# A two-layer graph kernel on eight cores: phases of four node tiles, and a fold on VectorE ahead of GpSimd's left sum

## Chip, cores, metric

One Trainium2 chip, all eight NeuronCores. Each core computes the same program on inputs rolled so that its own 512 output rows come first; the cores exchange nothing. The metric is the device time of the slowest core in microseconds (us), the median of the runs. Engine names in the profile: PE is TensorE (PEld its weight loads), DVE VectorE, ACT ScalarE, POOL GpSimd, SP SyncE, whose queue issues every DMA here. GpSimd's `L955` is line 955 of the kernel, and so on.

## What is computed

N = 4096 nodes with 256 channels, and a dense 4096 x 4096 float32 adjacency matrix A that holds about 0.1% nonzeros plus the diagonal. Cut to what matters:

```python
deg = sum(adj, axis=1); dinv = (deg + 1.0) ** (-0.5)
aug = dinv[:, None] * (adj + eye(n)) * dinv[None, :]
x = layernorm(x + relu(aug @ x @ weight))           # first layer, all 4096 nodes
# second layer, on this core's 512 rows:
h = x @ W_sa; e = where(adj != 0, exp(-leaky_relu(s_left + s_right, 0.01)), 0)
x_a = e / (sum(e, axis=1) + 1e-5) @ h
x_b = adj @ (x @ W_gcnb) + b_gcnb
attn_a, attn_b = sigmoid(concat(adj @ x, x) @ Wa.T + ba), sigmoid(concat(adj @ x, x) @ Wb.T + bb)
return layernorm(x + sigmoid(attn_a * x_a + attn_b * x_b))
```

Every core computes the first layer for all nodes, since its second layer needs all of them. So it reads all of A, 67 MB in blocks, and most of it a second time in rows.

## The kernel before

**Tiles, chunks, units.** The 4096 nodes are 32 node tiles of 128 (the contraction) and 8 chunks of 512 result nodes. The first layer's product is a sum over node tiles for each chunk. `agg[:, chunk, half, :]` in SBUF keeps it, for the two halves of the 256 channels. `Y = x @ weight` is made on TensorE in batches of up to four tiles (units of kind Y) and stored in `nodes`. A unit of kind L is a chunk `i` with a group of two or four tiles: one block of A^T, 128 x (count x 512), is loaded to `raw`. ScalarE rounds it to `part_hi` (L832), VectorE forms the rest `part_lo` (L585), and TensorE runs three matmuls of 512 columns for each tile and each half (hi x hi, hi x lo, lo x hi; L482): 12 of them a tile pair, 24 a unit of four tiles. When a phase's units of a chunk are done, VectorE adds the two PSUM banks to `agg` (`keep`, L597 and L599), two units later in its own order (`keep_upto(u.n - 2)`).

**Phases.** The stationary operand is Y scaled by `dinv`, and `dinv` of a node tile needs its full degree. So the work runs in phases (L40): a phase is a range of node tiles, and in it all 8 chunks are taken. Before the change there are 11 phases: eight of two tiles, two of four, and the last of eight, in which the second layer (units A and E) is woven in.

**Degrees.** A tile's degree is put together of two parts. Columns from the phase's own first tile on (all columns for the first four tiles) are loaded as row pieces of up to 1024 columns and summed by ScalarE (`row_sum`, L817), through four buffers. The columns ahead of them come from the blocks that passed earlier: for a summed unit (`summed(k, i)`), GpSimd adds the block's tiles into `deg_left[:, chunk]` (`left_sum`, L945 to L959, L955 in the profile), with a drain behind each addition. TensorE adds `deg_left` up over the partitions with a column of ones (`left_degrees`, L494) and VectorE adds the parts (`degrees`, L614 and L618).

**The turn from phase k to k+1.** VectorE forms the degrees at the unit that lies `AHEAD` from the phase's end; GpSimd takes their power -0.5 (`roots`, L964) one unit later, ahead of that unit's left sum but behind the left sums of all units before it. ScalarE makes `sta_hi` of each tile (L839) behind its pass over the phase's last unit, and VectorE makes `sta_lo` (L625) behind its subtraction of the last unit and ahead of the next keep. The last unit's matmuls need the bank which that keep frees.

**Order and buffers.** Each engine runs its program in order. Within a phase, chunks that the next phase's degrees need come first, then the other summed ones, then the rest (`chunk_order`, L64). On GpSimd the diagonal of the following unit is added (L942) ahead of the current unit's left sum. `raw` has six places of two tiles, so six small blocks or three of four tiles; `part_hi` and `part_lo` have as many. SyncE issues a block when the block that held its place has been subtracted (L382) and, if summed, left-summed (L384); the row pieces of the next phase stand between the blocks in the same queue (`phase_steps`), each waiting for the row sum four pieces before it (L364).

**The start.** Weights and the first eight tiles of x are loaded, Y of the first four phases (`EARLY_Y`) is made, and all row pieces of phase 0 are summed. Then the first block's matmuls can run.

## Time and profile before

| | |
|---|---|
| runs | 594.54, 595.36, 595.71 us; median 595.36 us |
| profiled execution, span of the slowest core (core 1) | 593.8 us |
| spans of the eight cores | 585.3 to 593.8 us |
| median span and clock of cores 0 to 3, and 4 to 7 | 590.3 us at 0.953; 590.8 us at 0.952 |
| TensorE matmul busy | 515.7 us, 87% |
| VectorE | 472.5 us, 80% |
| ScalarE | 328.9 us, 55% |
| GpSimd | 329.0 us, 55% |
| DMA | 124.37 MB, mean 209 GB/s |

The profile gives the span from the first to the last instruction. What lies around it isn't in the profile: the median of the runs is 1.6 us above the profiled span. Durations are those of one execution. A busy share is the mean over all stages, and the stages of this kernel have different limits, so the strips in 40 slices and windows cut at the phases say more than the totals. Matmuls overlap: one of 512 columns lasts 0.39 us in the records while the next begins 0.23 us after it, so lengths of TensorE's work are read from start to start. Behind a wait, "<-" names what ended it.

### The profile page before, as it was taken

How to read it: one execution, taken by the hardware profiler on the slowest of the kernel's cores; microseconds unless marked ns; L12 is line 12 of the kernel's file. 1: busy time of each engine (PE TensorE's matmuls, PEld its weight loads, DVE VectorE, ACT ScalarE, POOL GpSimd, SP SyncE). 2: the span in 40 equal slices, each digit the busy share in tenths (PEclk: the TensorE clock that was granted, in tenths of full speed). 3: DMA queues.
4: the chain of work that ended last, by engine and by line, in shares of the span. 5: the costliest groups of instructions: out<-in, count | busy, mean ns of one | idle time of the engine just before them, and what ended most of it. 6: DMA issues, size and time to landing. Idle time of an engine off the chain costs nothing.

```text
span 593.8 us, 6725 instructions; the slowest of 8 cores (585.3 to 593.8 us)
## 1 busy us (share of the span) xinstructions
PE 515.7 (87%) x2282; PEld 421.3 (71%) x2282; DVE 472.5 (80%) x613; ACT 328.9 (55%) x443; POOL 329.0 (55%) x243
## 2 busy tenths in 40 slices
PE   4269898887989899979999999998998698969894
PEld 3246676776878687858888888886886486857673
DVE  3137999896989999896686475699899989798955
ACT  3556736655665846635545663465744474737611
POOL 0114999899999966555237020353355636557581
PEclk9678898899999999989999999999898899989998
DMA  7999997999999999956893977951514433220000
GB/s 224 222 298 329 291 318 186 297 317 309 255 287 321 319 283 288 285 190 208 274 309 151 330 284 230 323 173 71 214 33 179 116 141 110 103 72 1 0 1 36
DMA packets 30098, 124.37 MB, mean 209 GB/s; under 512 B 3824, under 2 KB 5104, under 8 KB 24432
## 3 DMA queue, kind: packets, MB, share of 16 engines
q1 hardware_dynamic: 30064, 123.95, 66.0%
q8 instruction: 18, 0.29, 0.2%
q14 instruction: 16, 0.13, 0.1%
HBM read 123.41 MB, written 0.52 MB: 209 GB/s over the span
## 4 chain that ended last, share of the span: by engine, by line
POOLq 31%; PE 23%; issue 15%; DVE 14%; POOL 6%; DMA 6%; DVEq 2%; ACT 2%; SPq 0%; ACTq 0%
PE bank_l L482 13%; POOLq L957 12%; POOLq L959 12%; PE bank_a L482 7%; DVE part_lo L585 5%; POOLq L997 5%; DMA pieces<-in_rows 4%; DVE product L649 3%; POOL deg_left L972 2%; DMA raw<-in_blocks 2%; DVE nodes L639 2%; DVE agg L599 2%; POOL dinv L964 2%; PE bank_e L510 1%; POOLq L999 1%
## 5 line engine op out<-in xcount | busy, mean ns | idle before, releaser
L585 DVE TENSOR_TENSOR part_lo<-raw,part_hi 128x1024 fp32r<-128x1024 f32 (+1 forms) x104 | 185.9, 1788 | 54.7 <-ACT part_hi L832 54.2
L832 ACT ACTIVATE part_hi<-raw 128x1024 fp32r<-128x1024 f32 (+1 forms) x104 | 143.6, 1387 | 122.6 <-POOL raw L942 39.1
L955 POOL TENSOR_TENSOR deg_left<-deg_left,raw 128x512 f32<-128x512 f32 (+1 forms) x100 | 177.3, 1773 | 20.6 <-DMA raw<-in_blocks 6.7
L482 PE MATMUL bank_l<-part_hi,sta_hi 128*128 128x512 f32 x288 | 119.4, 415 | 31.8 <-ACT sta_hi L839 11.7
L482 PE MATMUL bank_a<-part_hi,sta_hi 128*128 128x512 f32 x272 | 111.5, 410 | 27.6 <-DVE agg L599 12.8
L482 PE MATMUL bank_l<-part_lo,sta_hi 128*128 128x512 f32 x288 | 116.3, 405 | 0.0
L482 PE MATMUL bank_l<-part_hi,sta_lo 128*128 128x512 f32 x288 | 116.1, 404 | 0.0
L482 PE MATMUL bank_a<-part_hi,sta_lo 128*128 128x512 f32 x272 | 109.6, 403 | 0.0
L482 PE MATMUL bank_a<-part_lo,sta_hi 128*128 128x512 f32 x272 | 109.1, 401 | 0.0
L817 ACT ACTIVATE pieces<-pieces 128x1024 f32<-128x1024 f32 (+3 forms) x80 | 77.7, 971 | 31.7 <-DMA pieces<-in_rows 30.9
L482 PEld LDWEIGHTS bank_l<-part_hi,sta_hi 128*128 128x128 f32 x288 | 56.7, 197 | 47.6 <-DVE part_lo L585 20.6
L482 PEld LDWEIGHTS bank_a<-part_hi,sta_hi 128*128 128x128 f32 x272 | 53.3, 196 | 44.3 <-issue 28.1
L995 POOL TENSOR_TENSOR deg_left<-deg_left,pieces 128x512 f32<-128x512 f32 x31 | 58.8, 1897 | 23.8 <-DVE pieces L675 19.9
L972 POOL TENSOR_TENSOR deg_left<-deg_left,nodes 128x256 f32<-128x256 f32 x32 | 28.0, 906 | 73.1 <-ACT deg_left L856 72.9
L482 PEld LDWEIGHTS bank_l<-part_hi,sta_lo 128*128 128x128 f32 x288 | 56.7, 197 | 12.8
L482 PEld LDWEIGHTS bank_l<-part_lo,sta_hi 128*128 128x128 f32 x288 | 57.1, 198 | 11.8 <-DVE part_lo L585 0.2
L599 DVE TENSOR_TENSOR agg<-bank_l,agg 128x512 f32<-128x512 f32 x84 | 54.5, 681 | 8.6 <-PE bank_l L482 7.6
L482 PEld LDWEIGHTS bank_a<-part_lo,sta_hi 128*128 128x128 f32 x272 | 53.5, 197 | 10.9
L482 PEld LDWEIGHTS bank_a<-part_hi,sta_lo 128*128 128x128 f32 x272 | 52.8, 194 | 11.6
L964 POOL TENSOR_TENSOR dinv<-degp,half 128x2 f32<-128x2 f32 (+2 forms) x11 | 15.4, 1404 | 71.5 <-DVE degp L618 43.3
L599 DVE TENSOR_TENSOR agg<-bank_a,agg 128x512 f32<-128x512 f32 x74 | 47.8, 680 | 3.3 <-PE bank_a L482 3.2
L625 DVE SCALAR_TENSOR_TENSOR sta_lo<-nodes,dinv,sta_hi 128x256 fp32r<-128x256 f32 x32 | 32.4, 1065 | 4.0 <-ACT sta_hi L839 4.0
(108 smaller groups left out, 641.9 us busy)
## 6 DMA issues: line engine op xcount, KB each, us to landing
pieces<-in_rows SPq DMA_DIRECT2D x66, 512.0 KB, 9.8
raw<-in_blocks SPq DMA_DIRECT2D x64, 512.0 KB, 10.0
raw<-in_blocks SPq DMA_DIRECT2D x32, 1024.0 KB, 7.3
raw<-in_own SPq DMA_DIRECT2D x8, 1024.0 KB, 5.0
pieces<-in_rows SPq DMA_DIRECT2D x8, 256.0 KB, 10.6
nodes<-in_xt SPq DMA_DIRECT2D x4, 512.0 KB, 9.6
nodes<-in_x SPq DMA_DIRECT2D x2, 1024.0 KB, 9.4
nodes<-in_x SPq DMA_DIRECT2D x1, 2048.0 KB, 15.2
```

Source lines behind the costliest of these rows:

```text
L482: ins = pe.matmul(banks[h][:], sta[:, s, h * P:(h + 1) * P], mov[:, cols], start=first and n == 0, stop=last and n == len(order) - 1)
L585: dve.tensor_tensor(part(part_lo, u), source(u), part(part_hi, u).bitcast(F32), ALU.subtract).then_inc(lo_ready, 1)
L599: dve.tensor_tensor(agg[:, u.i, h, :], banks[h][:], agg[:, u.i, h, :], ALU.add).then_inc(kept[h], 1)
L625: ins = dve.scalar_tensor_tensor(out=sta_lo[:, t % STA, :], in0=nodes[:, t, :], scalar=dinv[:, t:t + 1], in1=sta_hi[:, t % STA, :].bitcast ...
L817: act.activation(piece, piece, ACT.Copy, accum_out=deg_parts[:, st, w:w + 1]).then_inc(row_done, 1)
L832: act.activation(part(part_hi, u), source(u), ACT.Copy).then_inc(hi_ready, 1)
L955: ins = pool.tensor_tensor(to, p, q, ALU.add)
L957: pool.drain()
L959: pool.drain()
L972: pool.tensor_tensor(val[:, r, :], val[:, r, :], nodes[:, RT * c + r, :], ALU.add).then_inc(added, 1)
L995: ins = pool.tensor_tensor(e_sum, e_sum, e, ALU.add)
L997: pool.drain()
```

## The change

All phases but the last get four node tiles, so there are seven phases instead of eleven. `FIRST_SUMMED`, the buffers and the last phase stay. The tables that go with the phases are rewritten: Y of the first two phases is made ahead (`EARLY_Y` 2, the same eight tiles), the loads of xt follow the new phases, the constants are loaded at the end of phase 2 (`SETUP` 3), and `AHEAD` is 2: degrees are formed at the last unit but one of a phase, and the roots at the last one. Row pieces are spread over all units of a phase but two.

For a summed unit VectorE, behind its subtraction and a drain, adds the raw block's second tile into its first (`fold`). GpSimd's left sum waits for that fold, and adds tiles 0, 2 and 3 to `deg_left`: three additions, or two in phase 0, where the first of them adds two raw tiles. As every phase begins at a chunk's border, the left sum is always over whole tiles. The whole diff:

```diff
--- before.py
+++ after.py
@@ -37,7 +37,7 @@
 EPS = 1e-5
 SLOPE = 0.01
 
-PHASES = [(0, 2), (2, 4), (4, 6), (6, 8), (8, 10), (10, 12), (12, 14), (14, 16), (16, 20), (20, 24), (24, 32)]
+PHASES = [(0, 4), (4, 8), (8, 12), (12, 16), (16, 20), (20, 24), (24, 32)]
 LAST = len(PHASES) - 1
 FIRST_SUMMED = 1
 LAG = 3
@@ -81,14 +81,14 @@
 
 
 
-EARLY_Y = 4
-
-XT_LOADS = [(0, 2, -2), (2, 8, -1), (8, 12, 3), (12, 16, 5), (16, 20, 6), (20, 24, 8), (24, 32, 9)]
-SETUP = 6
+EARLY_Y = 2
+
+XT_LOADS = [(0, 4, -2), (4, 8, -1), (8, 12, 0), (12, 16, 1), (16, 20, 2), (20, 24, 3), (24, 32, 4)]
+SETUP = 3
 
 X_LOADS = [(0, 8, 0), (8, 24, 3), (24, 32, 6)]
 
-AHEAD = 3
+AHEAD = 2
 
 BATCHES = [(k, t, min(t + RT, PHASES[k][1])) for k in range(LAST + 1) for t in range(*PHASES[k], RT)]
 
@@ -306,7 +306,7 @@
         deg_ready = sem("deg_ready")
         dinv_ready = sem("dinv_ready")
         stahi_ready, sta_ready = sem("stahi_ready"), sem("sta_ready")
-        diagonal_done, sums_done = sem("diagonal_done"), sem("sums_done")
+        diagonal_done, folded, sums_done = sem("diagonal_done"), sem("folded"), sem("sums_done")
         hi_ready, lo_ready, unit_used = sem("hi_ready"), sem("lo_ready"), sem("unit_used")
         sums_ready = sem("sums_ready")
         kept = [sem("kept0"), sem("kept1")]
@@ -346,7 +346,7 @@
             if u.kind == "L":
                 return {"l": bank_l, "a": bank_a, "e": bank_e}[u.bank]
             if u.kind == "Y" and u.n < START[0]:
-                return [(bank_e + bank_t)[u.n]]
+                return [bank_e, bank_t][u.n]
             return bank_a if u.kind == "A" else bank_e
 
         def sta_slot(u, t):
@@ -584,6 +584,10 @@
                 dve.wait_ge(hi_ready, u.n + 1)
                 dve.tensor_tensor(part(part_lo, u), source(u), part(part_hi, u).bitcast(F32), ALU.subtract).then_inc(lo_ready, 1)
 
+            def fold(u):
+                first = raw_block(u)[:, 0:CHUNK]
+                dve.tensor_tensor(first, first, raw_block(u)[:, CHUNK:2 * CHUNK], ALU.add).then_inc(folded, 1)
+
             def keep(u):
                 banks = banks_of(u)
                 if u.result % CHUNKS == 0:
@@ -685,8 +689,10 @@
                 low(u)
             for u in UNITS[:START[0]]:
                 dve.wait_ge(unit_used, u.n + 1)
-                dve.tensor_copy(nodes[:, u.tiles[0]:u.tiles[1], :].rearrange("p t d -> p (t d)"),
-                                banks_of(u)[0][:, 0:u.width]).then_inc(y_kept, 1)
+                t0, t1 = u.tiles
+                for j in range(0, t1 - t0, 2):
+                    ins = dve.tensor_copy(nodes[:, t0 + j:t0 + j + 2, :].rearrange("p t d -> p (t d)"), banks_of(u)[j // 2][:])
+                ins.then_inc(y_kept, 1)
             degrees(0)
             low(UNITS[START[0]])
             stationary_low(0)
@@ -695,6 +701,9 @@
                 for u in units:
                     if u.n > START[0]:
                         low(u)
+                    if u.summed:
+                        dve.drain()
+                        fold(u)
                     if u.n == START[k + 1] - 1:
                         stationary_low(k + 1)
                     keep_upto(u.n - 2)
@@ -943,12 +952,11 @@
                 ins.then_inc(diagonal_done, 1)
 
             def left_sum(u):
-                raw_loaded(pool, u)
-                first = max(0, PHASES[u.k][1] - RT * u.i) * P
-                to = deg_left[:, u.i - FIRST_SUMMED, first:]
-                tile = [raw_block(u)[:, t * CHUNK + first:(t + 1) * CHUNK] for t in range(u.count)]
+                pool.wait_ge(folded, u.sums)
+                to = deg_left[:, u.i - FIRST_SUMMED, :]
+                tile = [raw_block(u)[:, t * CHUNK:(t + 1) * CHUNK] for t in (0, 2, 3)]
                 if u.k == 0:
-                    terms = [(tile[0], tile[1])] + [(to, b) for b in tile[2:]]
+                    terms = [(tile[0], tile[1]), (to, tile[2])]
                 else:
                     terms = [(to, b) for b in tile]
                 for n, (p, q) in enumerate(terms):
```

## Rows read from the trace of the kernel before

**Rows 1.** The page: busy times; tenths busy in 40 slices of 14.8 us

```profile
PE 515.7 (87%) x2282; PEld 421.3 (71%) x2282; DVE 472.5 (80%) x613; ACT 328.9 (55%) x443; POOL 329.0 (55%) x243
...
DVE  3137999896989999896686475699899989798955
...
POOL 0114999899999966555237020353355636557581
```

**Rows 2.** Windows: stretch; PE, PEld, DVE, ACT, POOL busy (instructions); clock; DMA share, GB/s

```profile
30.30:95.40 65.10, 53.90 (x197) 41.64 (x198) 49.63 (x57) 39.38 (x58) 42.64 (x32) 0.87 0.92 284
95.40:151.50 56.10, 48.80 (x213) 39.38 (x212) 46.69 (x58) 34.05 (x52) 50.46 (x33) 0.97 0.95 295
151.50:203.10 51.60, 47.86 (x226) 39.60 (x224) 48.43 (x62) 32.70 (x52) 47.72 (x30) 1.00 0.98 296
203.10:260.70 57.60, 53.06 (x249) 44.16 (x250) 53.81 (x63) 34.66 (x53) 39.01 (x25) 0.97 0.91 274
260.70:308.30 47.60, 47.60 (x226) 39.75 (x225) 37.22 (x32) 25.98 (x31) 17.84 (x13) 1.00 0.81 254
308.30:360.70 52.40, 51.63 (x257) 43.53 (x256) 33.19 (x37) 27.43 (x32) 14.54 (x9) 1.00 0.68 246
```

**Rows 3.** The chain: start, length, what; one unit of four tiles on TensorE

```profile
355.44 5.44 PE bank_a L482 x24
```

**Rows 4.** Groups by line and form: count, busy us, mean ns, idle before

```profile
L955 POOL TENSOR_TENSOR deg_left<-deg_left,raw 128x512 f32<-128x512 f32 x94 | 172.1, 1831 | 19.7 <-DMA raw<-in_blocks 6.7 <-issue 5.6
...
L585 DVE TENSOR_TENSOR part_lo<-raw,part_hi 128x2048 fp32r<-128x2048 f32 x40 | 94.1, 2355 | 27.9 <-ACT part_hi L832 27.6
...
L599 DVE TENSOR_TENSOR agg<-bank_l,agg 128x512 f32<-128x512 f32 x84 | 54.5, 681 | 8.6 <-PE bank_l L482 7.6
...
L839 ACT ACTIVATE sta_hi<-nodes,dinv 128x256 fp32r<-128x256 f32 x32 | 13.9, 499 | 11.1 <-POOL dinv L964 11.1
...
L955 POOL TENSOR_TENSOR deg_left<-raw 128x512 f32<-128x512 f32 x7 | 9.0, 1281 | 18.3 <-DMA raw<-in_blocks 18.1 <-DMA eye_sb<-in_eye 0.2
...
L585 DVE TENSOR_TENSOR part_lo<-nodes,part_hi 128x512 fp32r<-128x512 f32 x8 | 5.3, 685 | 5.4 <-ACT part_hi L832 5.3
```

**Rows 5.** Timeline at the start: start, length, engine, line [idle before <-releaser]

```profile
26.27 1.06 ACT L817 ACTIVATE pieces<-pieces 128x1024 f32<-128x1024 f32 x1 [1.25 <-DMA pieces<-in_rows]
...
30.34 1.19 PE L482 MATMUL bank_l<-part_hi,sta_hi 128*128 128x512 f32 x2 [11.73 <-ACT sta_hi L839]
...
30.89 0.87 DVE L625 SCALAR_TENSOR_TENSOR sta_lo<-nodes,dinv,sta_hi 128x256 fp32r<-128x256 f32 x2
```

**Rows 6.** Timeline and a window (as rows 2), turn to tile 16

```profile
249.93 5.79 DVE L625 SCALAR_TENSOR_TENSOR sta_lo<-nodes,dinv,sta_hi 128x256 fp32r<-128x256 f32 x4
...
256.47 0.77 PE L482 MATMUL bank_a<-part_hi,sta_hi 128*128 128x512 f32 x1 [4.12 <-DVE agg L599]
...
256.50:259.00 2.50, 2.50 (x6) 2.02 (x7) 2.50 (x2) 0.00 (x0) 2.36 (x2) 0.50 0.03 10
```

**Rows 7.** Windows of 30 us from the start, columns of rows 2

```profile
0.00:30.00 30.00, 9.95 (x48) 9.45 (x48) 7.08 (x15) 15.07 (x25) 2.15 (x6) 0.84 0.86 224
30.00:60.00 30.00, 23.49 (x77) 17.45 (x78) 16.57 (x21) 18.26 (x27) 10.11 (x10) 0.82 0.99 314
60.00:90.00 30.00, 26.11 (x109) 20.82 (x107) 28.39 (x31) 16.65 (x26) 27.73 (x18) 0.94 0.94 298
```

**Rows 8.** Timeline of GpSimd in the two old phases of four tiles

```profile
244.31 1.02 POOL L964 TENSOR_TENSOR dinv<-degp,half 128x4 f32<-128x4 f32 x1 [7.75 <-DVE degp L618]
...
268.06 8.37 POOL L955 TENSOR_TENSOR deg_left<-deg_left,raw 128x512 f32<-128x512 f32 x4 [0.16 <-issue]
...
311.62 1.72 POOL L942 TENSOR_TENSOR raw<-raw,eye_sb 128x128 f32<-128x128 f32 x4 [9.94 <-DMA raw<-in_blocks]
```

**Rows 9.** Timeline of SyncE, ScalarE: a 1 MB block, issued, first read

```profile
276.51 0.80 SPq L392 DMA_DIRECT2D raw<-in_blocks  x2
...
283.22 1.91 ACT L832 ACTIVATE part_hi<-raw 128x2048 fp32r<-128x2048 f32 x1 [3.42 <-DMA raw<-in_blocks]
```

## Prediction

> **What bounds the kernel now.** I read the page first: its busy times and its strips of 40 slices of 14.8 us. VectorE stands at 80% and TensorE at 87% of the span, but the strips show two different kernels: up to slice 17 the rows of GpSimd and VectorE are nearly all 9s, and later GpSimd falls off [rows 1]. So the second view is a table of windows, cut where TensorE begins node tiles 0, 4, 8, 12, 16, 20 and 24 [rows 2]. There the reader is to see three stages. Tiles 0 to 3 take 65.1 us, with DMA at 0.92. Tiles 4 to 15, in pairs, take 56.1, 51.6 and 57.6 us: VectorE is busy for 46.7 to 53.8 us of each, and GpSimd for 50.5 us of the first. Tiles 16 to 19, already one phase of four, take 47.6 us with TensorE busy throughout. That is TensorE's own price: a unit of 24 matmuls ends every 5.44 us [rows 3], eight make 43.6, and one batch of Y and the degree matmuls fill the rest. So tiles 4 to 15 stand 56.1 + 51.6 + 57.6 - 3 x 47.6 = 22.5 us above TensorE's price, and this is what the change can win. What comes behind tile 24's start, at 360.7 us, is not altered.
>
> **What is removed.** Phases 0 to 7 become phases 0 to 3. In them 64 blocks of two tiles become 32 of four, so 32 results of two banks each need not be added to agg: 64 instructions of 0.68 us, 43.6 us of VectorE, and 32 times the fixed part of a subtraction. GpSimd's additions fall from 107 to 74 (27 summed blocks, three each, two in phase 0), 33 x 1.83 = 60 us [rows 4]. On VectorE a new fold costs at least what a 512-wide subtraction from SBUF costs, 0.69 us, 27 of them 18.5 us [rows 4]; the drain ahead of it I take between 0 and 0.2 us, as a following instruction starts anyway when the subtraction ends. Per unit of four tiles VectorE then has 2.35 + 0.69 + 1.36 = 4.4 us, less than TensorE's 5.44, and GpSimd 3 x 1.83 = 5.5 us for a summed unit, about as much. Both were above it before. So both stop being the bound of tiles 4 to 15.
>
> GpSimd's addition takes 1.28 us where it reads raw blocks while VectorE waits, and 1.83 us on average otherwise [rows 4]; the 256-wide sta_lo step takes 0.87 us for two at the start, where GpSimd is idle, and 5.79 us for four in the turn to tile 16, where it adds [rows 5, 6]. The Trainium skill (SBUF — State Buffer, Who interferes with whom) says that a VectorE instruction with two SBUF inputs and a GpSimd instruction that reads SBUF exclude each other for their whole length, and that one with a single SBUF input does not. By that rule the change swaps harmless additions from PSUM for 27 folds that exclude GpSimd; a fold that must first wait out one addition would make VectorE's unit 4.4 + 1.28 = 5.7 us, and the sum below 15 x 0.25 = 4 us longer for the 15 summed units of phases 1 to 3. The trace agrees with the rule's first half.
>
> **The start.** Phase 0 needs the degrees of all its tiles. They come from 16 row pieces of 0.52 MB instead of 8. The eighth is summed at 26.27 us, the first block's matmul begins at 30.34 us [rows 5]. In the first 30 us the DMA engines move 224 GB/s, in the next 30 us 314 [rows 7]. Eight pieces are 4.2 MB: 18.7 us at the first rate, 13.4 at the second. I take 16.5, since the stretch begins in the slow part, and 0.9 us for the wider ScalarE pass. First matmul at about 48 us (44.5 to 50).
>
> **Phase 0.** Up to its last block the queue must carry 0.3 + 1.0 MB of weights and xt, 8.4 of rows, 8.4 of blocks, 7.3 of phase 1's rows and 0.5 of xt, together 25.9 MB. Before, 6.7 + 9.4 + 8.9 = 25.1 MB have come in by 90 us [rows 7]. With about 0.9 MB of later loads in flight beside it, 1.7 MB are then missing, and the last block lands near 95.4 us (91 to 98). Before phase 0's end a row of steps then stands in line, because AHEAD is 2 and GpSimd forms the roots behind the left sum of the last summed unit, which now waits for its fold. Counted from that landing: the subtraction of the unit before, whose block landed some 3 us earlier, ends after 1.4; fold with drain 0.9; two additions 3.7; roots 1.1 [rows 8]; four passes to sta_hi 2.0; four sta_lo steps 1.9, as GpSimd now waits for the next fold meanwhile (5.8 if it did not [rows 6]); keep of one bank 0.7 [rows 4]. TensorE starts the last unit 11.7 us after the landing, having been idle for about 5 us. Before, such turns show the same wait: 4.12 us for agg, and a granted clock of 0.50, which is 1.2 GHz, afterwards [rows 6]; that costs this unit 1.7 us, so it takes 7.2. Phase 1 begins near 95.4 + 18.9 = 114.3, where tile 4 began at 95.4 before [rows 2]: 19 us lost (12 to 24). The two turns of the old phases 0 and 1 are in those 95.4.
>
> **Phases 1 to 3.** If TensorE is never short they cost 47.6 us each [rows 2]. What can hold them is the ring of three large raw blocks, since a block is released only by its left sum. Its cycle: pass 1.92 and subtraction 2.35 [rows 4, 9], fold 0.9, three additions 5.5 to 6.3 (three quarters of the 8.37 us for four [rows 8]), and a load of 1 MB, 276.51 to 283.22 = 6.7 us [rows 9]; 17.4 to 18.2 us for three units, against 3 x 5.44 = 16.3. So every summed unit slips by 0.4 to 0.6 us while TensorE has up to one unit in hand. That is 2.4 to 3.6 us over phase 1's six, 2 to 3 over phase 2's five, under 2.4 over phase 3's four. Another delay lies at the end of phases 1 and 2: GpSimd adds the diagonal of the next unit first, and stood 9.94 us waiting for that block before its left sum [rows 8]; in phase 1 the roots, in phase 2 the last block's load stand behind it. From zero, if the unit in hand covers it, to 4 us a phase, if it does not. I take phase 1 at 50, phase 2 at 50 and phase 3 at 48, together 148 us where tiles 4 to 15 took 165.3 [rows 2]: 17 us won (22.5 down to 9). DMA holds none of them: phase 1 carries 15.2 MB, 49 us at 311 GB/s, much of it already inside, and the later ones less.
>
> **The rest.** Phases 4 and 5 have the old shape, with three and two summed blocks. Their fold delays the left sum by about 5 us and shortens it by 1.83; the old ones ran without a gap on TensorE, so I cost this at nothing. If TensorE's unit in hand were gone, it would be the 3 us difference in each. EARLY_Y and the other loads shift work that lies ahead of the first matmul or in unused gaps: zero.
>
> **The sum.** Tile 16 begins at 114.3 + 148 = 262.3 us, against 260.7: +1.6 us on the span of 593.8. The median of the runs, 595.36, lies 1.6 us above that span; the same difference on top of 595.4 gives 597.0 us.
>
> **The rivals.**
> A, the gain survives: TensorE stays a unit behind VectorE at the turns, so no turn costs anything, and the larger blocks (8 KB per partition) load faster. For it: the turn at tile 20 had no idle time in a window with TensorE busy for 47.60 of 47.60 us [rows 2]. Against it: phase 0 is fed by DMA, where nothing can be in hand. It gives phase 1 at 107 us and 3 x 47.6 behind it, tile 16 at 249.8, 11 us less: 584.5 us. The Trainium skill (DMA: Bandwidth & Descriptors, Bandwidth) gives a better efficiency to a transfer of 1 MB than to smaller ones, which speaks for this rival; no row here separates it from the load of the queue.
> B, slower: the release of raw blocks takes GpSimd's place as the bound. Place: the wait of the queue for the left sum, ahead of the next block, in phases 1 and 2. It decides as soon as the cycle of a ring of three is above 16.3 us with nothing in hand, and the cycle above is already. If row pieces stretch the load to 9 us, it is 20.5 us, 6.8 a unit: (6.8 - 5.44) x 11 = 15 us in phases 1 and 2 in place of my 4.8, so 607 us.
> C, both ends cancel, which is the forecast itself: what the middle wins pays for the later start.
>
> **Chances.** Forecast (592 to 602) 0.48, of it 0.09 faster, 0.13 within 0.2% and 0.26 slower; A 0.26, all but 0.01 of it faster; B 0.26, slower. About 0.2%, 1.2 us, is what a measurement of this kernel can tell from no change. Faster 0.34, same 0.14, slower 0.52. Bounds: the early ends (107, then 3 x 47.6) give 584.5, the late ends (119, then 53 + 53 + 50) give 609.7; I set 585 to 610. The likeliest case's own range is 592 to 602.
>
> **What would show it.** The first bank_l matmul at 44.5 to 50 us; TensorE at tile 4 near 114 and at tile 16 near 262; TensorE idle for some 5 us before phase 0's last unit, released by VectorE's agg; L625 below 0.6 us a step; GpSimd's busy time down by about 60 us and VectorE's by about 30; the queue waiting for deg_left in phases 1 and 2 if B holds. The prediction is wrong if phase 1 begins before 107 us, if the sta_lo steps stay at 1.5 us, or if phases 1 and 2 are far from 50.

## The result and the profile after

| | before | after |
|---|---|---|
| median of the runs | 594.95 us (594.17 to 595.71) | 617.7 us (616.17 to 619.91) |
| profiled execution, slowest core | 593.8 us | 615.5 us (core 5) |
| ratio | | 1.0386, 95% interval 1.0366 to 1.0407 |

The changed kernel is 3.9% slower; the forecast was 597. The page of the kernel after (busy times, then the strips of 40 slices, now 15.4 us each; compare [rows 1]):

```profile
PE 515.1 (84%) x2282; PEld 421.3 (68%) x2282; DVE 433.3 (70%) x533; ACT 326.1 (53%) x407; POOL 261.9 (43%) x206
...
DVE  3004556876758689548677757679999999898965
...
POOL 0003326666357448207406100044375517458491
```

What the change was to remove is gone: VectorE has 39 us less work and GpSimd 67 us less, and the unbroken rows of 9s in the first half are gone from both. Yet the time grew. The windows, cut at the start of the same tiles as in [rows 2] (0, 4, 8, 12, 16, 20, 24; columns as there), say where:

```profile
0.00:48.00 48.00, 7.89 (x49) 7.71 (x49) 8.02 (x13) 26.14 (x42) 1.20 (x5) 0.71 0.93 262
48.00:115.50 67.50, 54.38 (x200) 42.98 (x201) 39.49 (x43) 38.55 (x53) 28.04 (x21) 0.85 0.91 280
115.50:168.70 53.20, 49.84 (x225) 40.68 (x225) 38.03 (x36) 27.86 (x34) 32.85 (x23) 0.97 0.78 245
168.70:223.60 54.90, 49.85 (x225) 40.48 (x224) 38.67 (x41) 30.00 (x39) 26.75 (x21) 0.97 0.81 275
223.60:280.60 57.00, 51.96 (x233) 42.48 (x234) 39.68 (x38) 29.70 (x34) 25.59 (x19) 0.97 0.74 251
280.60:332.70 52.10, 49.15 (x226) 40.84 (x225) 38.35 (x36) 24.97 (x29) 24.40 (x16) 0.97 0.68 237
332.70:383.80 51.10, 51.10 (x257) 43.57 (x256) 34.18 (x37) 29.10 (x34) 9.89 (x9) 1.00 0.72 255
```

Tile 4 begins at 115.5 us instead of 95.4: 20.1 us lost. Tiles 4 to 15 take 53.2 + 54.9 + 57.0 = 165.1 us where they took 165.3: the middle wins nothing. Tiles 16 to 19 take 52.1 instead of 47.6: 4.5 us more. Tiles 20 to 23 and the last phase win 1.3 and 1.4. In phases 1 to 3 no engine is the bound any more: VectorE is busy for some 38 to 40 us of 53 to 57, GpSimd for 26 to 33, DMA at 0.74 to 0.81. And TensorE still doesn't reach its 47.6: it is idle for 165.1 - 151.7 = 13.4 us of the three, and its granted clock is 0.97 in each of them (before 0.97, 1.00 and 0.97).

The groups by line and form (count, busy us, mean ns, idle before; compare [rows 4]):

```profile
L585 DVE TENSOR_TENSOR part_lo<-raw,part_hi 128x2048 fp32r<-128x2048 f32 x72 | 177.1, 2462 | 86.1 <-ACT part_hi L841 85.5
...
L963 POOL TENSOR_TENSOR deg_left<-deg_left,raw 128x512 f32<-128x512 f32 x67 | 114.2, 1705 | 77.8 <-DVE raw L589 70.2 <-issue 1.0
...
L589 DVE TENSOR_TENSOR raw<-raw 128x512 f32<-128x512 f32 x27 | 27.1, 1003 | 2.5
...
L629 DVE SCALAR_TENSOR_TENSOR sta_lo<-nodes,dinv,sta_hi 128x256 fp32r<-128x256 f32 x32 | 13.3, 480 | 7.5 <-ACT sta_hi L848 7.5
```

A fold costs 1.00 us on average, not 0.69. GpSimd now idles 70.2 us for it (L589), where its additions idled 19.7 us before. The sta_lo step takes 480 ns (1065 before). Two views of waits (engine, line, releaser: us, times, longest), first the queue's own, then ScalarE's:

```profile
SPq L384 <- POOL deg_left L963: 114.4, 21, 8.5
```

```profile
ACT part_hi L841 <- POOL raw L951: 48.4, 7, 14.1
```

For 114.4 us the queue stands at a block whose place waits for a left sum; in the kernel before it was 79.6 us. In tiles 4 to 15 alone it is 68.8 us against 49.5 us in the kernel before:

```profile
SPq L384 <- POOL deg_left L963: 68.8, 13, 8.5
```

```profile
SPq L384 <- POOL deg_left L955: 49.5, 19, 4.5
```

That is the place of the prediction's rival B. The other wait, ScalarE's, is for a diagonal that GpSimd has still to add (39.1 us in the kernel before).

The timeline in phase 3 shows one turn of the ring of three raw blocks (start, length, engine, line):

```profile
217.87 1.92 ACT L841 ACTIVATE part_hi<-raw 128x2048 fp32r<-128x2048 f32 x1 [3.04 <-DMA raw<-in_blocks]
...
219.82 2.29 DVE L585 TENSOR_TENSOR part_lo<-raw,part_hi 128x2048 fp32r<-128x2048 f32 x1 [0.71 <-ACT part_hi L841]
...
222.21 0.69 DVE L589 TENSOR_TENSOR raw<-raw 128x512 f32<-128x512 f32 x1
...
222.98 6.23 POOL L963 TENSOR_TENSOR deg_left<-deg_left,raw 128x512 f32<-128x512 f32 x3 [12.64 <-DVE raw L589]
...
228.16 1.60 DVE L589 TENSOR_TENSOR raw<-raw 128x512 f32<-128x512 f32 x1
...
229.30 0.33 SPq L392 DMA_DIRECT2D raw<-in_blocks  x1
...
229.68 1.28 DVE L603 TENSOR_TENSOR agg<-bank_a,agg 128x512 f32<-128x512 f32 x2
...
230.51 0.47 PE L482 MATMUL bank_a<-part_hi,sta_hi 128*128 128x512 f32 x1 [1.17 <-DVE agg L603]
...
236.18 1.92 ACT L841 ACTIVATE part_hi<-raw 128x2048 fp32r<-128x2048 f32 x1 [3.39 <-DMA raw<-in_blocks]
...
243.13 4.95 POOL L963 TENSOR_TENSOR deg_left<-deg_left,raw 128x512 f32<-128x512 f32 x3 [0.63 <-DVE raw L589]
...
248.24 1.72 POOL L951 TENSOR_TENSOR raw<-raw,eye_sb 128x128 f32<-128x128 f32 x4 [0.16 <-issue]
...
250.04 1.92 ACT L841 ACTIVATE part_hi<-raw 128x2048 fp32r<-128x2048 f32 x1 [8.64 <-POOL raw L951]
```

Pass, subtraction, fold and three additions follow each other. The last addition ends at 229.21, the next block is issued at 229.30 and first read at 236.18: 18.3 us for three units, 6.1 a unit against TensorE's 5.44.

A part of the wait comes from the order on VectorE. TensorE needs the bank that the keep of two units back frees, and this keep stands behind the subtraction and the fold of the new block. Here the subtraction ends at 228.06, the fold holds VectorE until 229.76, the keep follows, and TensorE, idle for 1.17 us, begins at 230.51. TensorE has ten such gaps of 0.7 to 2.6 us in phases 1 to 3. Nine end with a keep; in six of these nine the fold stands between the subtraction and the keep, for 0.7 to 1.8 us, which covers up to 5.3 of the 13.4 us.

Then the second delay: the diagonal of a unit stands in GpSimd's queue behind the left sum of 243.13, and ScalarE waits 8.64 us. The chain of waits leads from there to one unit on TensorE:

```profile
254.33 7.38 PE bank_l L482 x24
```

It follows 1.94 us of idle time and takes 7.38 us instead of 5.44. The first matmuls run at the full clock of 2.4 GHz. Then, from 255.65 to 259.00, the granted clock is 0.51, its lower level of 1.2 GHz, and they follow each other in 0.43 us instead of 0.23. In phases 1 to 3 only the gaps of 1.82, 1.94 and 2.63 us have such a stretch behind them; behind the other seven, of 0.73 to 1.42 us, the clock stays at full. Two windows, one behind the gap of 1.82 us and one behind that of 1.17 us:

```profile
156.60:159.90 3.30, 3.30 (x9) 2.62 (x8) 1.48 (x1) 0.91 (x3) 2.36 (x1) 0.50 0.63 176
```

```profile
230.50:236.00 5.50, 5.49 (x24) 4.40 (x24) 4.58 (x3) 2.29 (x3) 5.07 (x3) 1.00 0.84 248
```

### The profile page after: what moved, and what is told of

It reads as the page before. It is cut to its first block, busy times and chain, and to the rows that moved or that the text cites. A ratio compares the mean times of both kernels' runs of the same rounds, so it can differ in the third digit from the quotient of the medians.

```text
span 615.5 us, 6456 instructions; the slowest of 8 cores (605.9 to 615.5 us)
## 1 busy us (share of the span) xinstructions
PE 515.1 (84%) x2282; PEld 421.3 (68%) x2282; DVE 433.3 (70%) x533; ACT 326.1 (53%) x407; POOL 261.9 (43%) x206
## 4 chain that ended last, share of the span: by engine, by line
issue 22%; POOLq 22%; PE 21%; DVE 13%; DMA 7%; POOL 7%; ACT 5%; DVEq 3%; SPq 0%; ACTq 0%
PE bank_l L482 11%; POOLq L965 9%; PE bank_a L482 8%; POOLq L967 6%; DVE part_lo L585 5%; POOLq L1005 4%; DMA pieces<-in_rows 4%; DMA raw<-in_blocks 3%; POOL deg_left L980 3%; DVE product L653 3%; DVE nodes L643 2%; ACT part_hi L841 2%; DVEq L756 1%; PE bank_e L510 1%; POOL dinv L972 1%
## 5 line engine op out<-in xcount | busy, mean ns | idle before, releaser
L585 DVE TENSOR_TENSOR part_lo<-raw,part_hi 128x2048 fp32r<-128x2048 f32 x72 | 177.1, 2462 | 86.1 <-ACT part_hi L841 85.5
L841 ACT ACTIVATE part_hi<-raw 128x2048 fp32r<-128x2048 f32 x72 | 138.0, 1919 | 162.9 <-DMA raw<-in_blocks 63.7
L963 POOL TENSOR_TENSOR deg_left<-deg_left,raw 128x512 f32<-128x512 f32 x67 | 114.2, 1705 | 77.8 <-DVE raw L589 70.2
L826 ACT ACTIVATE pieces<-pieces 128x1024 f32<-128x1024 f32 (+1 forms) x80 | 79.0, 987 | 24.2 <-DMA pieces<-in_rows 22.9
L482 PEld LDWEIGHTS bank_l<-part_hi,sta_lo 128*128 128x128 f32 x288 | 57.6, 200 | 12.9
L1003 POOL TENSOR_TENSOR deg_left<-deg_left,pieces 128x512 f32<-128x512 f32 x31 | 54.9, 1771 | 22.9 <-DVE pieces L679 19.4
L482 PEld LDWEIGHTS bank_a<-part_hi,sta_lo 128*128 128x128 f32 x272 | 52.7, 194 | 11.7
L972 POOL TENSOR_TENSOR dinv<-degp,half 128x4 f32<-128x4 f32 (+1 forms) x7 | 11.6, 1654 | 103.2 <-DVE degp L622 60.5
L603 DVE TENSOR_TENSOR agg<-bank_l,agg 128x512 f32<-128x512 f32 x52 | 33.6, 682 | 8.2 <-PE bank_l L482 7.5
L482 PE MATMUL bank_e<-part_hi,sta_hi 128*128 128x512 f32 x80 | 32.2, 402 | 2.1 <-DVE part_lo L585 2.1
L482 PE MATMUL bank_e<-part_hi,sta_lo 128*128 128x512 f32 x80 | 31.2, 390 | 0.0
```

Of the source, the lines that this page charges most:

```text
L482: ins = pe.matmul(banks[h][:], sta[:, s, h * P:(h + 1) * P], mov[:, cols], start=first and n == 0, stop=last and n == len(order) - 1)
L585: dve.tensor_tensor(part(part_lo, u), source(u), part(part_hi, u).bitcast(F32), ALU.subtract).then_inc(lo_ready, 1)
L603: dve.tensor_tensor(agg[:, u.i, h, :], banks[h][:], agg[:, u.i, h, :], ALU.add).then_inc(kept[h], 1)
L826: act.activation(piece, piece, ACT.Copy, accum_out=deg_parts[:, st, w:w + 1]).then_inc(row_done, 1)
L841: act.activation(part(part_hi, u), source(u), ACT.Copy).then_inc(hi_ready, 1)
L963: ins = pool.tensor_tensor(to, p, q, ALU.add)
```

## The experiments

Medians below stand beside a median of the kernel before of 594.7 to 595.6 us; a ratio is to that kernel, and differences between experiments are good to about 1 us. Phase lengths are those of the profiled execution, from the first matmul of one phase to that of the next.

**1. The fold away, phases of four kept.**

```diff
-                    if u.summed:
-                        dve.drain()
-                        fold(u)
...
-                    terms = [(tile[0], tile[1]), (to, tile[2])]
+                    terms = [(tile[0], tile[1])] + [(to, b) for b in tile[2:]]
```

> The changed kernel with the old left sum: VectorE folds nothing, GpSimd adds all four tiles of a summed block and starts when the block has landed. Phases as changed. Theory R, the release of the three large raw blocks through subtraction, fold and left sum sets the pace of phases 1 to 3: from landing to release it is now 1.9 + 2.3 + 0.9 + 6.1 = 11.2 us, without the fold about 8 us (four additions took 7.3 to 8.4 us), 1 us less per summed block of a ring of three, 15 of them in phases 1 to 3, so 8 to 15 us faster than the changed kernel: 603 to 610 us. Theory G, GpSimd's own throughput matters more: four additions of 1.83 us are 7.3 us a unit against TensorE's 5.44, which the fold had cured, so without it 5 to 15 us slower than the changed kernel: 622 to 632 us. The time up to tile 4 stays within 3 us of 115.5 us by both.

Measured: 626.51 us, 1.0512 (1.0469 to 1.0556), 8.8 us slower than with the fold. Phase 0 takes 74.1 us instead of 67.5; phases 1 to 3 take 54.8, 61.3 and 50.9, together 167.0 instead of 165.1. So most of what the fold saves, it saves in phase 0. In phases 1 to 3 it costs about what the saved addition is worth: the queue waits for left sums for 47.1 us there instead of 68.8, and the phases are no shorter.

**2. The fold alone, in the kernel before.** The same fold for all its summed units (49 of 512 columns, 3 of 256); GpSimd adds one tile less.

> The kernel before with its eleven phases, and only the fold: VectorE adds the second tile of each of 52 summed blocks to the first, GpSimd's additions fall from 107 to 62 (one for a block of two tiles, three for one of four; a copy of one tile in phase 0). If VectorE was the bound of the two-tile phases beside GpSimd (46.7 to 53.8 us busy of windows of 51.6 to 57.6), 40 folds of 0.7 to 1.6 us in tiles 4 to 15 put 15 to 40 us on it and the kernel is 8 to 25 us slower than before: 603 to 620 us. If GpSimd was the bound, as the chain of waits said (31% of it in its queue), 45 fewer additions win more than the folds cost: 580 to 590 us.

Measured: 595.79 us, 0.9998 (0.9985 to 1.0010), outside both expectations. The groups of VectorE, of this kernel and then of the kernel before:

```profile
L585 DVE TENSOR_TENSOR part_lo<-raw,part_hi 128x1024 fp32r<-128x1024 f32 x64 | 82.3, 1285 | 20.1 <-ACT part_hi L840 20.1
...
L590 DVE TENSOR_TENSOR raw<-raw 128x512 f32<-128x512 f32 x49 | 36.9, 754 | 4.5
...
L630 DVE SCALAR_TENSOR_TENSOR sta_lo<-nodes,dinv,sta_hi 128x256 fp32r<-128x256 f32 x32 | 14.0, 489 | 0.9 <-ACT sta_hi L847 0.9
```

```profile
L585 DVE TENSOR_TENSOR part_lo<-raw,part_hi 128x1024 fp32r<-128x1024 f32 x64 | 91.8, 1434 | 26.8 <-ACT part_hi L832 26.7
...
L625 DVE SCALAR_TENSOR_TENSOR sta_lo<-nodes,dinv,sta_hi 128x256 fp32r<-128x256 f32 x32 | 32.4, 1065 | 4.0 <-ACT sta_hi L839 4.0
```

The folds add 36.9 + 1.3 us to VectorE. The subtractions (-9.5) and the sta_lo steps (-18.4) give 27.9 of it back, presumably because they meet fewer GpSimd additions. GpSimd's busy time in tiles 0 to 15 falls from 179.8 to 77.9 us, and the time doesn't move: GpSimd's relief alone is worth nothing while VectorE is busy for 50 to 51 us of each of these windows of 52 to 66.

**3. The first phase in two of two tiles, with and without the fold.** Phases (0,2), (2,4), (4,8) and on.

> The changed kernel, but its first phase of four tiles is split into two phases of two (fold, and all later phases of four, as changed). The start theory says that the 20 us by which tile 4 begins later (115.5 against 95.4 us) are the price of a wide first phase: tile 4 then begins at 94 to 98 us again and the time is 617.7 - 20 = 598, 595 to 602 us. If instead the delay is made good or lost elsewhere (phases 1 to 3 fed by DMA, which was ahead in the changed kernel only because TensorE was late), phase 1 gets longer by some of it and the time is 603 to 615 us.

> Both edits: the first phase split into two of two tiles, and the old left sum on GpSimd without a fold. If start and release add up, it is the time of the split alone less what leaving out the fold won in the changed kernel. By theory R 585 to 592 us, which would beat the kernel before; by theory G 600 to 612 us.

Measured: 618.09 us, 1.0378 (1.0353 to 1.0404), and 623.36, 1.0464 (1.0442 to 1.0486). Windows of the first of them:

```profile
67.00:114.30 47.30, 29.16 (x104) 21.90 (x105) 27.60 (x38) 27.79 (x45) 13.11 (x11) 0.86 0.96 286
```

Its first matmul is back at 29.5 us, and tile 4 begins at 114.3 all the same: phase (2,4) takes 47.3 us with DMA at 0.96. The loss doesn't belong to the start; it belongs to the phase ahead of which the degrees of four tiles have first to be complete.

**4. The left sums away.** GpSimd's additions, the folds and the queue's wait for them are left out (deg_left isn't computed).

> The changed kernel with the left sums left out: no fold on VectorE, GpSimd only clears deg_left in phase 0 and touches one column for each later summed block, and a raw block is released by its subtraction alone. The degrees are therefore not the reference's. GpSimd still adds the diagonals and takes the roots. Theory R (the release of three large raw blocks through fold and left sum, 9 us behind the subtraction, holds phases 1 to 3): tiles 4 to 15 fall from 165.1 us to near TensorE's 3 x 47.6 = 143 us, 143 to 150, and the time is 595 to 602 us. Theory D (the blocks and row pieces cannot come faster, since the queue is in order and a row piece waits for ScalarE): tiles 4 to 15 stay at 158 us or more, the time at 610 us or more.

Measured: 597.96 us, 1.0048 (1.0029 to 1.0067). Windows of phases 1 to 3:

```profile
112.20:165.20 53.00, 49.39 (x226) 40.71 (x224) 31.90 (x33) 31.10 (x39) 5.76 (x10) 0.97 0.96 298
165.20:212.60 47.40, 47.40 (x226) 39.85 (x225) 32.58 (x35) 29.33 (x37) 5.64 (x10) 1.00 0.93 294
212.60:261.70 49.10, 49.10 (x234) 41.33 (x233) 30.14 (x31) 26.95 (x31) 5.14 (x7) 1.00 0.77 247
```

Phases 2 and 3 fall from 54.9 and 57.0 us to 47.4 and 49.1, with TensorE busy throughout: that excess belongs to the left sums. The run takes out the folds, GpSimd's additions and the queue's wait together and doesn't say which of the three it was. Phase 1 stays at 53.0, now with DMA at 0.96, and phase 4 at 51.4.

**5. The row pieces short.** From phase 1 on each row piece has only 128 columns; the rest of the rows is neither loaded nor summed.

```diff
+    wide = PIECE if k == 0 else P
```

> The changed kernel with the row pieces of phases 1 to 6 cut to 128 columns each (the same number of pieces, 64 KB in place of 512): their row sums leave out the rest of the columns. The folds, left sums and block loads are whole. It takes 33 MB out of the queue. If the data ahead of tile 4 (25.9 MB, of it 7.3 of rows) set the end of phase 0, tile 4 begins at 48 + 44 + turn = 97 to 103 us in place of 115.5. By theory R phases 1 to 3 win no more than 3 us each, as a block's load gets somewhat shorter in the ring: tiles 4 to 15 150 to 162 us and the time 585 to 600 us. By theory D they fall to 143 us too, and the time is 575 to 582 us.

Measured: 603.08 us, 1.015 (1.0112 to 1.0187). Tile 4 begins at 102.9 instead of 115.5 us, so 12.6 of the 20.1 us lost there are the rows of the second phase. Phases 1 to 3 take 54.0, 52.1 and 55.2 us: the excess there stays.

**6. Both away.** Experiments 4 and 5 together: no left sums, and row pieces of 128 columns from phase 1 on.

> The kernel after with two parts left out: GpSimd's left sums (with VectorE's additions ahead of them), and all but the first 128 columns of the row pieces of phases 1 to 6. Theory that the two halves cover for each other in the second phase: without left sums alone its length was 53.0 us, with short row pieces alone 54.0; with both gone it falls to 47 to 48 us like the later ones, phases 2 and 3 are 47 to 49, and the time is about 573 to 580. Rival, that something that neither part carries (the transfers of the blocks themselves) sets the second phase: it stays at 52 to 54 us and the time is 581 to 588.

Measured: 578.04 us, 0.9705 (0.9692 to 0.9719). Windows of phases 0 to 4:

```profile
48.90:103.00 54.10, 49.26 (x201) 40.15 (x202) 33.88 (x35) 24.79 (x53) 8.60 (x12) 0.91 0.76 238
103.00:150.30 47.30, 47.30 (x225) 39.77 (x224) 31.83 (x31) 22.61 (x39) 6.87 (x10) 1.00 0.62 206
150.30:197.70 47.40, 47.40 (x225) 39.81 (x225) 32.51 (x35) 22.32 (x37) 5.62 (x10) 1.00 0.62 209
197.70:246.80 49.10, 49.10 (x233) 41.33 (x232) 30.56 (x31) 21.43 (x31) 4.93 (x7) 1.00 0.45 157
246.80:294.20 47.40, 47.40 (x225) 39.82 (x224) 32.93 (x33) 21.02 (x29) 7.90 (x12) 1.00 0.66 236
```

Phase 1 falls to 47.3 us, which neither half did. It has two limits that lie close together, the transfers with the row pieces (53.0) and the left sums (54.0), and each hides the other. Phase 4 does the same: 51.4 and 51.8 us in experiments 4 and 5, 47.4 here. The start at 48.9 us remains, and so does 54.1 us for phase 0: with all the rest gone tile 4 still begins 7.6 us later than before the change. From tile 4 to tile 20 this kernel takes 191.2 us where the kernel before takes 212.9. Those 21.7 us are the most that the change could have won there, since this kernel leaves out work that the kernel before does.

**7. The diagonals on VectorE, the rows of scores later, and both.** In the first, VectorE instead of GpSimd adds the diagonal of the following unit, behind its fold. In the second, VectorE copies `score_rows` half a phase later, and the last xt is loaded a phase later.

```diff
+                            raw_loaded(dve, soon)
...
+                                ins = dve.tensor_tensor(square, square, eye_sb[:], ALU.add)
...
-                            diagonal(soon)
```

> The changed kernel with the diagonal of the next unit added by VectorE, behind its subtraction, fold and keep, in place of GpSimd, behind the left sum of the unit before last (all phases but the last). ScalarE stood 48 us in seven waits for GpSimd's diagonals. If these waits lead, phase 3 (57 us, TensorE idle ahead of the diagonal unit) falls by 3 to 6 us, phases 1 and 2 by 1 to 3 us each: 605 to 612 us. If they only stand beside the late release of blocks, the time stays within 616 to 620 us.

> The changed kernel with two things moved: VectorE waits for the attention weights' rows (made by TensorE at the end of phase 3) and copies them five units later, in phase 4, and the last load of xt, which waits for the same rows, is issued in phase 5 in place of phase 4. In the changed kernel VectorE stood 6.5 us and the queue 13.3 us there, and TensorE later idled 2.95 us with a slow restart in phase 4, which took 52.1 in place of 47.6 us. If that wait is the cause, phase 4 takes 47.6 to 49 us and the time is 612 to 615 us. If the release of raw blocks causes it, phase 4 stays at 51 to 53 us and the time at 616 to 619.

> The changed kernel with both remedies: VectorE adds the diagonals, and the attention rows' copy and the last xt load are moved later. If diagonals and that wait are separate places (phases 1 to 3, phase 4), their gains of 9.7 and 4 us add up: 603 to 606 us. If one hides the other: 606 to 610 us. What is left against the kernel before, 8 to 11 us, is then the row data of the first wide phase, less what phases 1 to 3 win.

Measured: diagonals 608.03 us, 1.0214 (1.0182 to 1.0247); later copy 613.75, 1.0315 (1.0291 to 1.0340); both 603.49, 1.0142 (1.0119 to 1.0165). 9.7 and 4.0 us won alone, 14.2 together: they add. With the diagonals on VectorE phase 3 takes 51.4 us instead of 57.0 and phase 2 52.0 instead of 54.9; phase 1 stays (54.2), and phase 4 too (51.5). The later copy brings phase 4 back (window of that run):

```profile
281.80:329.20 47.40, 47.40 (x226) 39.81 (x225) 35.21 (x34) 25.09 (x29) 19.36 (x14) 1.00 0.76 266
```

What it undoes is seen in the timeline of the kernel after, in two instructions:

```profile
275.30 0.69 DVE L719 COPY score_rows<-bank_t 128x512 f32<-128x512 f32 x1 [6.47 <-PE bank_t L535]
```

```profile
299.99 0.77 PE L482 MATMUL bank_a<-part_hi,sta_hi 128*128 128x512 f32 x1 [2.95 <-DVE agg L603]
```

VectorE stands 6.47 us at the end of phase 3 for a matmul of the second layer, with its subtractions queued behind, and the queue's last xt load waits 13.3 us for the same matmul, with blocks behind it. In phase 4 TensorE then runs dry for 2.95 us.

**8. The same diagonals in the kernel before, without and with the fold.**

> The kernel before, with nothing but the diagonals moved from GpSimd to VectorE. In it ScalarE waited 39 us for GpSimd's diagonals in seven waits, and GpSimd is 98% busy in tiles 4 to 12. If that handover leads, 2 to 6 us faster than before: 589 to 593 us. If VectorE is an equal bound there (46.7 to 53.8 us busy of windows of 51.6 to 57.6), its additional 4 instructions a tile group cost what GpSimd wins: 594 to 598 us.

> The kernel before with the fold and with the diagonals on VectorE. The fold alone left the time as it was, with VectorE busy for 50.4 to 51.2 us of each 52.2 to 55.9 us window and GpSimd at 15 to 22. If VectorE is the bound now, more work on it makes it slower: 597 to 602 us. If the in-order handover from GpSimd is what is left, it is 1 to 4 us faster: 591 to 594 us.

Measured: 603.23 us, 1.0135 (1.0113 to 1.0156), and 604.52, 1.0157 (1.0136 to 1.0178). The first was expected at 598 us at most, and is 8 us slower than the kernel before. VectorE gets 24 additions of 0.60 us, 13.4 us in all, while GpSimd gives up work. With experiment 2 this fits a kernel held by VectorE and the chain through it in tiles 0 to 15, though GpSimd is as busy. It isn't shown: VectorE's busy time in tiles 0 to 15 rises by 5.7 us here and by 4.8 us in experiment 2, which cost nothing. The new place of the diagonals in VectorE's order can be the cost as well, as ScalarE waits 26.0 us for them in five waits.

**9. AHEAD 3, and a fold of 1024 columns, on top of the two of experiment 7.** The wide fold adds tiles 2 and 3 into 0 and 1 at once, and leaves GpSimd two additions (one in phase 0).

> The changed kernel with both remedies (603.5 us) and AHEAD 3: degrees are formed one unit earlier and the roots ahead of the left sum of the last unit but one, and the row pieces have one unit less of room. If the turn behind the last left sum is what keeps phases 0 and 1 long, tile 4 begins 2 to 5 us earlier, phase 1 takes 49 to 53 us in place of 57.3, and the time is 595 to 601 us. If the blocks themselves come late there, since more row pieces now stand ahead of each of them, nothing is won: 603 to 608 us.

> The changed kernel with both remedies (603.5 us) and a fold of twice the width: VectorE adds tiles 2 and 3 of a block to tiles 0 and 1 in one instruction of 1024 columns, and GpSimd adds two tiles (one addition in phase 0). It takes 27 additions of 1.7 us from GpSimd for 27 x 0.53 us on VectorE, so a block is released 1.2 to 1.5 us earlier. Theory R (release) expects 0.4 to 0.5 us less for each of the 20 summed blocks of a ring of three in phases 1 to 5, 598 to 602 us. If VectorE is near its bound, as in the two-tile phases, 603 to 606 us.

Measured: AHEAD 3 607.07 us, 1.0191 (1.0164 to 1.0217), 3.6 us slower than without, and tile 4 comes at 117.2 instead of 113.0; the wide fold 599.79, 1.0068 (1.0042 to 1.0093), 3.7 us faster than without. That fold takes 1.40 us, and saves one of GpSimd's additions of 1.60 us in each of 27 blocks. It is the best kernel with phases of four from tile 0.

**10. Phases of four only from tile 8.** Two tiles up to tile 7; the diagonals and the copy of experiment 7 in it. In the first the fold and VectorE's diagonals stand in all phases, in the second only in phases of four, and the third has the wide fold.

> Phases of two tiles for tiles 0 to 7, of four for 8 to 23, with fold, diagonals on VectorE and the late copy. The changed kernel loses 20 us at its first wide phase since the queue must bring the next wide phase's rows first, wherever that phase stands (splitting phase 0 alone moved the loss from tile 0 to tiles 2 and 3: tile 4 began at 114.3 us). If the wide phase begins at tile 8 the rows for it are 6.3 MB instead of 3.1, so phase (6, 8) lasts about 10 us longer (DMA at 0.9 or more before), and phases (8, 12) and (12, 16) win 3 to 8 us together against 51.6 and 57.6: 592 to 600 us. If the queue had the slack at tile 8, 585 to 591 us.

> Phases of two tiles for tiles 0 to 7 and of four for 8 to 23, with fold and VectorE's diagonals only in the phases of four; the two-tile phases run as in the kernel before. With both edits everywhere this split took 596.9 us. Moving the diagonals to VectorE cost the kernel before 8 us over eight phases of two, so confined to the phases of four it gives back about 4 us: 591 to 594 us, which would beat the kernel before. If the cost there was not the diagonals' place but their neighbourhood, it stays at 595 to 598 us.

> Phases of two tiles up to tile 7 and of four for tiles 8 to 23, the first addition on VectorE and the diagonals on VectorE in the phases of four alone, the rows of scores copied one unit later, and the first addition 1024 columns wide, so that GpSimd makes one addition of every block less. The same without the wide addition took 595.9 us against 595.5 for the kernel before. Theory that the left sum in GpSimd's queue still holds the release of the blocks: the phases from tile 8 to 15 take 1 to 2 us less each and the time is 592 to 594.5. Rival, that the first transfers of a phase of four set these phases: nothing changes, 595 to 597.

Measured: 596.85 us, 1.0036 (1.0018 to 1.0053); 595.92, 0.9998 (0.9981 to 1.0015); 595.86, 1.0008 (0.9993 to 1.0023). The best mixtures equal the kernel before and don't beat it. In the second, phases (8,12) and (12,16) take 51.3 and 53.3 us, 4.6 us less than tiles 8 to 15 before (51.6 + 57.6), but the phase ahead of the first wide one, (6,8), takes 36.6 us instead of 27.9: its queue has to bring the rows of four tiles. As in experiment 3, the toll moves with the first wide phase. Keeping the fold and the diagonals out of the phases of two was expected to give about 4 us back and gave 0.9 by the medians, 2.3 by the ratios. In the third the two phases take 50.5 and 55.3, so a shorter left sum is worth nothing here.

## Why the prediction was wrong

**What bounds the kernel before.** "Both were above it before", GpSimd and VectorE above TensorE, was true as a reading of busy times, and of the 22.5 us that tiles 4 to 15 stand above TensorE's price 21.5 were real: experiment 6 has phases 1 to 3 at 47.3 + 47.4 + 49.1 = 143.8 us. Phase 3 costs TensorE 49.1 us and not 47.6, as matmuls of the second layer (L535) lie in it.

**Work removed.** Right in direction. GpSimd fell by 67 us (60 forecast), VectorE by 39 (30 forecast). The fold was mis-sized: 1.00 us for 0.69, 27 of them 8.4 us more. The drop of the sta_lo steps was called: 0.48 us each, where they took 1.07 on average before.

**Start and phase 0.** The times were right: the first matmul at 48.0 us (48 forecast), tile 4 at 115.5 (114.3). Of the turn, 5 us of idle time ahead of the last unit were forecast and 3.8 came, released by VectorE's agg; the unit took 7.2 us, as forecast:

```profile
47.98 1.19 PE L482 MATMUL bank_l<-part_hi,sta_hi 128*128 128x512 f32 x2 [31.19 <-ACT sta_hi L848]
```

```profile
108.38 0.47 PE L482 MATMUL bank_a<-part_hi,sta_hi 128*128 128x512 f32 x1 [3.80 <-DVE agg L601]
...
115.55 0.39 PE L482 MATMUL bank_l<-part_hi,sta_hi 128*128 128x512 f32 x1
```

Inside the turn some luck was at work. The last block had landed by 94.6 (95.4 forecast), and TensorE began its unit at 108.38, 13.8 us later instead of 11.7. GpSimd took 3.71 us to add the diagonal, which the list of steps left out, and 2.87 us for the roots instead of 1.1; its two additions took 2.7 instead of 3.7.

**Phases 1 to 3: the step that failed.** "I take phase 1 at 50, phase 2 at 50 and phase 3 at 48, together 148 us" became 165.1: 17.1 of the 20.1 us between the forecast span of 595.4 and the measured 615.5. The ring's cycle was right (17.4 to 18.2 forecast, 18.3 seen). Four things were put wrong on top of it. First, the slip was taken at its low end, against a unit that TensorE has in hand. It had none: VectorE's keep, which frees the bank, stands behind the subtraction and the fold of the next block, so a late block shows as a gap. There are ten, 13.4 us in phases 1 to 3, where 5.2 were forecast for everything. Second, the gaps were priced as gaps alone. TensorE is busy for 151.7 us instead of 143.8; about 4.7 of these 7.9 us are the 23 matmuls at half the clock behind the three longest gaps. Third, the diagonal's wait was put at zero to 4 us a phase in phases 1 and 2 alone, with GpSimd waiting for the block. It was ScalarE that waited, 8.64 us in phase 3, for a diagonal that stood behind a left sum, and moving the diagonals gives 9.7 us back. Fourth, phase 3's 48 us lie below TensorE's own 49.1. The high ends of all the terms, 9.0 us of slips and 8 of diagonals, would have given 159.8 us, still 5.3 short. By experiment 4 the left sums with their folds hold 15.6 of the 21.3 us that phases 1 to 3 stand above the 143.8 of experiment 6; the other 5.7 are phase 1's, and go only when the row pieces are short as well. Rival B named the place and the wait, with a chance of 0.26, but priced it at 607: its 15 us over phases 1 and 2 instead of 4.8 are 10 us more, where phase 3, which it left alone, had the largest excess.

**The rest: "zero" failed too.** Phase 4 took 52.1 us instead of 47.6. I had costed the changed tables at nothing: with `SETUP` 3 the wait for the second layer's matmul and its copy stand at the end of phase 3. Moving them with the last xt load wins the 4.5 us back in phase 4 (experiment 7). They cost it only while blocks come late anyway, since experiment 6 has 47.4 us with the copy in its old place. The fold in phases 4 and 5 did cost nothing, as forecast.

**The sum.** +1.2 for tile 4, +17.1 for phases 1 to 3, +4.5 for phase 4, -1.3 and -1.4 behind: +20.1 us.

**Left open.** How much of the remaining 7.6 us at tile 4 (experiment 6) is the start alone and how much phase 0's own gap of 4.8 us wasn't tried. Nor was a ring of four large raw blocks, which would test the release directly, nor the keep ahead of the fold in VectorE's order. Until one of them is, the split of the 15.6 us between the late release, the fold ahead of the keep and the meetings of VectorE with GpSimd stays open.

## What to carry to other kernels

When work is batched into larger units on a ring of few buffers, reckon the whole round trip of one buffer (load, each engine in turn, release) and not the busy times: here every engine was under the bound in phases 1 to 3 and they took as long as before. Count a slip at full price unless a row shows the consumer ahead, see what stands in an engine's order ahead of the instruction that frees a bank, and add the matmuls at half the clock behind a gap where rows show them. A prerequisite that must be complete before a phase (here degrees of four tiles instead of two) moves its data ahead of the first such phase, wherever that stands; and of two limits that lie close together, taking one away shows nothing until the other is gone.

## What the runs showed of the hardware

A fold of 512 columns takes 0.69 us alone and 1.60 us where it meets a GpSimd addition (timeline above: it starts at 228.16, within the addition that ends at 229.21, and ends 0.55 us after that one). The Trainium skill (SBUF — State Buffer, Who interferes with whom) says that a VectorE instruction with two SBUF inputs, such as the fold, and a GpSimd instruction that reads SBUF exclude each other for their whole length; the trace agrees. Not expected was the total: with 102 us less of GpSimd's additions in tiles 0 to 15 VectorE's other instructions became 27.9 us shorter (experiment 2), nearly enough to pay for the folds.

TensorE's granted clock fell to its lower level behind three of the ten gaps in phases 1 to 3, those of 1.82, 1.94 and 2.63 us, and in two of the three only after a few matmuls at full clock (at 156.6 behind the gap that ended at 155.11, at 255.65 behind the one that ended at 254.33). Behind gaps of 0.73 to 1.42 us it stayed at full.
